# A Mamba block in a vision tower: softplus reordered, and two of eight channel tiles convolved on TensorE

### What is the reference?

```python
xn = x * jax.lax.rsqrt(jnp.mean(x * x, axis=-1, keepdims=True) + EPS) * norm_w
xz = jnp.einsum('bld,ed->ble', xn, in_proj_w)
x_inner, z = jnp.split(xz, 2, axis=-1)
xc = jnp.transpose(x_inner, (0, 2, 1))
xc = jax.lax.conv_general_dilated(xc, conv_w, window_strides=(1,), padding=[(KCONV - 1, 0)],
                                  dimension_numbers=('NCH', 'OIH', 'NCH'), feature_group_count=D_INNER)
xc = _silu(jnp.transpose(xc + conv_b[None, :, None], (0, 2, 1)))
x_ssm = jnp.einsum('bld,ed->ble', xc, x_proj_w)
dt = jax.nn.softplus(x_ssm[..., -1:] * dt_w[:, 0] + dt_b)
B_p, C_p = x_ssm[..., :STATE], x_ssm[..., STATE:2 * STATE]
def step(h, inp):                      # scanned over the tokens
    dt_t, B_t, C_t, u_t = inp
    dA = jnp.exp(dt_t[..., None] * A)
    h = dA * h + (dt_t * u_t)[..., None] * B_t[:, None, :]
    return h, jnp.sum(h * C_t[:, None, :], axis=-1) + D_param * u_t
return jnp.einsum('ble,de->bld', y * _silu(z), out_proj_w) + residual
```

### What does the change do?

Two things are changed together. Softplus: |x| is taken straight from PSUM, tile by tile; w - 1 is put by ScalarE into the buffer of the coming step sizes dt, which frees GpSimd from that subtraction and leaves it three steps, after units 10, 12 and 14 instead of four after units 9 to 12; max(x,0) is made from PSUM again by eight tile-wise operations one unit later; and the last sum is split so that the first tile is released alone. ScalarE takes the projection's result and starts softplus one unit earlier in its order, and GpSimd's addition of the residual moves from the end of a turn to the start of the next. Convolution: channel tiles 6 and 7 are copied by ScalarE from PSUM to SBUF, convolved on TensorE by four diagonal matrices each, back into the same PSUM bank, and ScalarE's SiLU reads them there. VectorE convolves the other six, and some of its side work moves between a unit's input and its scan. The first turn's data are prepared as before.

```diff
-TAP_AT, SILU_AT, TAKE_AT, STEP_AT = 5, 9, 11, 12
-LOG_AT = 9
-MEAN_OF, VAR_OF, SQUARE_AT, RESID_AT, SCALE_AT = 0, 2, 8, 13, 13
+TAP_AT, SILU_AT, TAKE_AT, STEP_AT = 5, 9, 10, 11
+LOG_AT = (10, 12, 14)
+MEAN_OF, VAR_OF, SQUARE_AT, RESID_AT, SCALE_AT = 0, 2, 8, (1, 3), 13
 CONV_AT, ADD_AT = 3, 11
+PE_TILES = PIECES[2]
+PE_CONV_AT = 3
...
-                    pe.wait_ge(conv_ready, q * ET + PIECES[j][-1] + 1)
+                    if j == 2 and not first:
+                        pe.wait_ge(pw_free, q)
+                    else:
+                        pe.wait_ge(conv_ready, dve_tiles(q) + PIECES[j][-1] + 1)
...
+
+            def conv(q):
+
+                pe.wait_ge(tap0, (q + 1) * ET)
+                for at in range(len(PE_TILES)):
+                    for s in range(KC):
+                        mm = pe.matmul(images(pw[2][:, at * MT:(at + 1) * MT])[:, :, s:TOK], diag[:, at * KC + s, :],
+                                       images(e1[:, at, :])[:, :, 0:TOK - s], start=(s == 0), stop=(s == KC - 1))
+                mm.then_inc(pe_conv, 1)
...
+                        if u == PE_CONV_AT:
+                            if first:
+                                pe.wait_ge(diag_set, len(PE_TILES) * KC)
+                            conv(g + 1)
...
+                if j == 2 and not first:
+                    n = len(PE_TILES)
+                    act.activation(e1[:, 0:n, :], pw[j][:, 0:n * MT].rearrange("p (j t) -> p j t", t=MT), ACT.Copy).then_inc(tap0, n)
+                    return
...
-            def silus(q, b):
-                act.wait_ge(conv_ready, (q + 1) * ET)
-                act.activation(xc[b][:, :, :], xc[b][:, :, :], ACT.Silu).then_inc(u_ready, 1)
+            def silus(q, b, first=False):
+                if first:
+                    act.wait_ge(conv_ready, ET)
+                    act.activation(xc[b][:, :, :], xc[b][:, :, :], ACT.Silu).then_inc(u_ready, 1)
+                else:
+                    act.wait_ge(pe_conv, q)
+                    for at, e in enumerate(PE_TILES):
+                        silu = act.activation(xc[b][:, e, :], pw[2][:, at * MT:(at + 1) * MT], ACT.Silu, bias=conv_b[:, e:e + 1])
+                    silu.then_inc(pw_free, 1)
+                    act.wait_ge(conv_ready, dve_tiles(q) + DT)
+                    act.activation(xc[b][:, 0:DT, :], xc[b][:, 0:DT, :], ACT.Silu).then_inc(u_ready, 1)
...
+                if not first:
+
+                    act.wait_ge(dt_ready, q * 2)
                 for e in range(ET):
-                    act.activation(dt[b][:, e, :], pw[1][:, 0:MT], ACT.Identity, bias=dt_b[:, e:e + 1],
-                                   scale=dt_w[:, e:e + 1]).then_inc(x_ready, 1)
-                act.wait_ge(x_ready, (q + 1) * ET)
-                if not first:
-
-                    act.wait_ge(dt_ready, q)
-                act.activation(ex[:, :, :], dt[b][:, :, :], ACT.Abs).then_inc(ln_steps, 1)
-                act.wait_ge(ln_steps, q * 5 + 1)
+                    act.activation(ex[:, e, :], pw[1][:, 0:MT], ACT.Abs, bias=dt_b[:, e:e + 1],
+                                   scale=dt_w[:, e:e + 1]).then_inc(abs_ready, 1)
+                act.wait_ge(abs_ready, (q + 1) * ET)
                 act.activation(ex[:, :, :], ex[:, :, :], ACT.Exp, scale=-1.0).then_inc(ln_steps, 1)
-                act.wait_ge(ln_steps, q * 5 + 2)
+                act.wait_ge(ln_steps, q * 4 + 1)
                 act.activation(e1[:, :, :], ex[:, :, :], ACT.Identity, bias=1.0).then_inc(ln_steps, 1)
-                act.activation(dt[b][:, :, :], dt[b][:, :, :], ACT.Relu).then_inc(ln_steps, 1)
-                act.wait_ge(ln_steps, q * 5 + 3)
-                act.activation(lp[:, :, :], e1[:, :, :], ACT.Ln).then_inc(ln_steps, 1)
+                act.wait_ge(ln_steps, q * 4 + 2)
+                act.activation(dt[b][:, :, :], e1[:, :, :], ACT.Identity, bias=-1.0).then_inc(ln_steps, 1)
+                act.activation(e1[:, :, :], e1[:, :, :], ACT.Ln).then_inc(ln_steps, 1)
+
+            def relus(q, b):
+                act.wait_ge(log_steps, q * 2 + 1)
+                for e in range(ET):
+                    act.activation(dt[b][:, e, :], pw[1][:, 0:MT], ACT.Relu, bias=dt_b[:, e:e + 1],
+                                   scale=dt_w[:, e:e + 1]).then_inc(relu_ready, 1)
...
+                    if u == 0 or u == 2:
+                        act.wait_ge(dt_ready, g * 2 + 1 + k)
...
+                        if u == STEP_AT + 1:
+                            relus(g + 1, 1 - b)
...
             def log_step(q, b, step):
 
                 if step == 0:
-                    pool.wait_ge(ln_steps, q * 5 + 5)
-                    pool.tensor_tensor(e1[:, :, :], e1[:, :, :], unit, ALU.subtract).then_inc(log_steps, 1)
+                    pool.wait_ge(ln_steps, q * 4 + 3)
+                    pool.tensor_tensor(ex[:, :, :], ex[:, :, :], dt[b][:, :, :], ALU.subtract).then_inc(log_steps, 1)
                 elif step == 1:
-                    pool.wait_ge(log_steps, q * 3 + 1)
-                    pool.tensor_tensor(e1[:, :, :], ex[:, :, :], e1[:, :, :], ALU.subtract).then_inc(log_steps, 1)
-                elif step == 2:
-                    pool.wait_ge(log_steps, q * 3 + 2)
-                    pool.tensor_tensor(lp[:, :, :], lp[:, :, :], e1[:, :, :], ALU.add).then_inc(log_steps, 1)
+                    pool.wait_ge(ln_steps, q * 4 + 4)
+                    pool.wait_ge(log_steps, q * 2 + 1)
+                    pool.tensor_tensor(e1[:, :, :], e1[:, :, :], ex[:, :, :], ALU.add).then_inc(log_steps, 1)
                 else:
-                    pool.wait_ge(log_steps, q * 3 + 3)
-                    pool.tensor_tensor(dt[b][:, :, :], dt[b][:, :, :], lp[:, :, :], ALU.add).then_inc(dt_ready, 1)
-
-            def turn(g, b, last=False, more=True):
+                    pool.wait_ge(log_steps, q * 2 + 2)
+                    pool.wait_ge(relu_ready, (q + 1) * ET)
+                    for lo, hi in ((0, 1), (1, ET)):
+                        pool.tensor_tensor(dt[b][:, lo:hi, :], dt[b][:, lo:hi, :], e1[:, lo:hi, :], ALU.add).then_inc(dt_ready, 1)
...
-                    if not last and LOG_AT <= u < LOG_AT + 4:
-                        log_step(g + 1, 1 - b, u - LOG_AT)
-                    if more and RESID_AT <= u < RESID_AT + 2:
-                        residual(g + 2, u - RESID_AT)
-
-            pool.wait_ge(pick_set, 3)
+                    if not last and u in LOG_AT:
+                        log_step(g + 1, 1 - b, LOG_AT.index(u))
+                    if not first and not last and u in RESID_AT:
+                        residual(g + 1, RESID_AT.index(u))
...
             def step_input(g, b, k):
+                if k < 2:
+                    dve.wait_ge(dt_ready, g * 2 + 1 + k)
                 if k == 0:
-                    dve.wait_ge(dt_ready, g + 1)
                     dve.wait_ge(u_ready, g + 1)
                 dve.tensor_tensor(du[k % 3], dt[b][:, k, :], xc[b][:, k, :], ALU.mult).then_inc(du_ready, 1)
...
+                    elif not last and CONV_AT <= u < CONV_AT + NP - 1:
+                        conv_piece(g + 1, 1 - b, u - CONV_AT)
+                    elif not first and ADD_AT <= u < ADD_AT + 2:
+                        add_tiles(g - 1, u - ADD_AT)
...
-                    if half == 0:
-                        if k < ET - 1:
-                            step_input(g, b, k + 1)
-                        elif not last:
-                            step_input(g + 1, 1 - b, 0)
+                    if half == 0 and k + 1 < ET:
+                        step_input(g, b, k + 1)
+                    if u == NU - 1 and not last:
+                        step_input(g + 1, 1 - b, 0)
...
                     if not last:
-                        if CONV_AT <= u < CONV_AT + NP:
+                        if CONV_AT <= u < CONV_AT + NP - 1 and half == 0:
                             conv_piece(g + 1, 1 - b, u - CONV_AT)
-                    if not first and ADD_AT <= u < ADD_AT + 2:
+                    if not first and ADD_AT <= u < ADD_AT + 2 and half == 0:
                         add_tiles(g - 1, u - ADD_AT)
...
+            for at, e in enumerate(PE_TILES):
+                for s in range(KC):
+                    dve.tensor_scalar(diag[:, at * KC + s, :], ident[:, :], conv_w[:, e, KC - 1 - s:KC - s], None, ALU.mult).then_inc(diag_set, 1)
```

More of the change, by code:

```diff
@@ L492, in mamba @@
         pick = sb("pick", [XP, P])
-        one = sb("one", [P, ET])
         xg = [sb(f"xg{i}", [P, FT, MT]) for i in range(2)]
@@ L505, in mamba @@
         e1 = sb("e1", [P, ET, MT])
-        lp = sb("lp", [P, ET, MT])
+        diag = sb("diag", [P, len(PE_TILES) * KC, P])
         xs = sb("xs", [XP, MT])
@@ L523, in mamba, with dve_tiles @@
             sem, ("u_ready", "z_ready", "xs_done", "xs_ready", "xs_out", "BC_in", "s_done"))
-        x_ready, ln_steps, log_steps, dt_ready, du_ready = map(
-            sem, ("x_ready", "ln_steps", "log_steps", "dt_ready", "du_ready"))
```

(89 more changed lines are left out.)

### What did one profiled run look like?

How to read it: one execution, slowest core, us unless ns; L and a number is a source line. 1 busy time by engine, 2 the same in 40 slices (tenths; PEclk the granted TensorE clock), 3 DMA queues, 4 the chain that set the end, 5 groups by cost and what they waited for, 6 DMA issues and landing times. The chain is left out here.

```text
span 3078.8 us, 47872 instructions
## 1 busy us (share of the span) xinstructions
PE 2499.6 (81%) x17070; PEld 2118.1 (69%) x17071; DVE 1969.0 (64%) x2723; ACT 1386.3 (45%) x3353; POOL 1234.7 (40%) x758
## 2 busy tenths in 40 slices
PE   5999996788888888888887760399999679999986
PEld 4999996788788887877876540144444357787875
DVE  7566325999999999999999452022222256677653
ACT  0332426777777777777777120011111123333432
POOL 3100003666666666666666106400000244554331
PEclk9988978899999999999999875699999887899996
DMA  5700000000000000000000006455755321111000
GB/s 208 302 1 1 1 1 29 29 29 30 29 30 29 30 29 30 29 30 29 29 29 29 7 0 199 125 187 170 245 171 181 101 59 29 51 49 31 8 8 14
DMA packets 63511, 201.49 MB, mean 65 GB/s; under 512 B 12346, under 2 KB 17594, under 8 KB 60474
## 3 DMA queue, kind: packets, MB, share of 16 engines
q1 hardware_dynamic: 25210, 96.31, 9.1%
q0 software_dynamic: 26272, 80.77, 8.2%
q10 hardware_dynamic: 11808, 21.50, 1.8%
HBM read 130.31 MB, written 68.23 MB: 64 GB/s over the span
## 5 line engine op out<-in xcount | busy, mean ns | idle before, releaser
L837 POOL TENSOR_TENSOR m_hs<-m_hs,m_BC 128x1040 f32<-128x1040 f32 x256 | 616.4, 2408 | 335.7 <-DVE m_hs L945 335.7
L757 ACT ACTIVATE m_dA<-m_dt,m_A 128x128 f32<-128x128 f32 x2048 | 616.2, 388 | 270.7 <-DVE m_hs L945 151.7
L636 PE MATMUL m_py<-m_hs,ident 128*128 128x130 f32 x4096 | 566.6, 297 | 165.8 <-POOL m_hs L837 165.7
L636 PEld LDWEIGHTS m_py<-m_hs,ident 128*128 128x128 f32 x4096 | 532.7, 209 | 185.3 <-POOL m_hs L837 182.9
L945 DVE TENSOR_TENSOR_SCAN m_hs<-m_dA,m_own 128x1040 f32<-128x1040 f32 x256 | 593.5, 2318 | 25.8 <-DVE m_own L934 16.1
L934 DVE TENSOR_TENSOR m_own<-m_BC,m_own 128x1040 f32<-128x1040 f32 x256 | 317.9, 1242 | 11.6 <-DVE m_hs L945 4.6
L588 PE MATMUL m_pw<-m_xg,m_w_in 128*128 128x130 f32 x2048 | 259.9, 285 | 46.0 <-DVE m_xc L898 34.8
L588 PEld LDWEIGHTS m_pw<-m_xg,m_w_in 128*128 128x128 f32 x2048 | 249.8, 200 | 51.3 <-DVE m_xc L898 40.0
L1376 PE MATMUL e_pG<-e_w_gu,e_xT 128*128 x656 | 235.6, 503 | 11.1 <-issue 7.2
L1356 POOL DMA_DIRECT2D e_x<-slots x80 | 43.1, 538 | 403.8 <-PE e_pX L1367 397.0
L1376 PEld LDWEIGHTS e_pG<-e_w_gu,e_xT 128*128 128x128 f32 x656 | 119.8, 192 | 91.7 <-issue 25.7
(11 more groups left out here) (274 smaller groups left out, 4602.8 us busy)
## 6 DMA issues: line engine op xcount, KB each, us to landing
m_BC<-xs SPq DMA_DIRECT2D x16, 2080.0 KB, 9.1
slots<-a_zero POOLq DMA_DIRECT2D x48, 512.0 KB, 39.1
e_w_gu<-in_gate_up_w SPq DMA_DIRECT2D x32, 768.0 KB, 5.0
e_x<-slots POOLq DMA_DIRECT2D x82, 256.0 KB, 3.0
slots<-e_y ACTq DMA_DIRECT2D x82, 256.0 KB, 2.5
e_w_d<-in_down_w SPq DMA_DIRECT2D x32, 256.0 KB, 5.6
out_h<-t_ho SPq DMA_DIRECT2D x8, 520.0 KB, 3.3
a_AT<-in_A_cols SPq DMA_DIRECT2D x8, 512.0 KB, 7.3
```

The lines of the kernel that those rows point to most:

```text
L636: mm = pe.matmul(py[k % 2][:, 0:MT], ident[:, :], hs[u % NB][:, n, :], start=False, stop=(half == 1 and n == HN - 1))
L757: act.activation(images(dA[u % NB][:, n, :])[:, :, 1:TOK], images(dt[b][:, k, :])[:, :, 1:TOK], ACT.Exp, scale=A[:, at:at + 1]).then_inc(d ...
L837: pool.tensor_tensor(hs[u % NB][:, :, :], hs[u % NB][:, :, :], BC[b][:, ST + half * HN:ST + (half + 1) * HN, :], ALU.mult).then_inc(prod_r ...
```

### What were the times without the change?

| | |
|---|---|
| median of 3 runs | 3083.64 us (3079.12 to 3083.67) |
| profiled execution | 3080.41 us, span 3078.8 us |
| busy over the span | PE 2499.6, DVE 1969.0, ACT 1386.3, POOL 1234.7 us |
| 900 to 1600 us of the span, inside the Mamba block (700 us) | DVE 653.61, PE 576.35, ACT 535.29, POOL 456.81 us busy |
| one turn, from one addition of output tiles on DVE (1020.79 us) to the next (1097.42 us) | 76.63 us |

### What happened to the run time?

Faster: a run takes 2.2% less time than it did.

| | before | changed |
|---|---|---|
| median | 3081.38 us (3079.02 to 3083.67, 4 runs) | 3012.2 us (3009.22 to 3017.36, 4 runs) |
| ratio | 1 | 0.9777 (95% interval 0.9759 to 0.9796) |
| profiled execution, span | 3080.41, 3078.8 us | 3014.59, 3013.0 us |
| first scan to last scan of the Mamba block | 512.2 to 1709.7 us | 505.7 to 1645.8 us |

A forecast was written before the change was run, and what follows sets the result against it. VectorE, busy 653.61 of 700 us, was taken to set the Mamba block's pace. Gains of 0.4, 0.9 and 2.0 make 3.3 us a turn, 50 us in fifteen, less about 2: 3036 us, range 3008 to 3072.

The forecast's parts named there:

- Convolution: VectorE loses 1.60 us of work a turn: Ahead of unit 12: six operations leave VectorE, saving 1.60 us a turn, mostly turned into longer waiting for TensorE; 0.4 counted.
- Softplus: 0.9 us a turn from the wait for the step sizes: VectorE's 1.1 us a turn wait for step sizes: tile 0 released alone, reader one unit later, 0.9 won.
- Softplus: 2.0 us a turn from the product of the step sizes (line 906): Line 906, stretched by GpSimd 3.1 us a turn: one pass fewer, spread over every second unit, gives back 2.0.
- The strongest way to the other side: Chain before unit 13: ScalarE's extra operations (2.9 us a turn) and TensorE's matmuls (1.95) outweigh 3.3 by 1.5; 3107 us; slower 0.10.
- The sum, 50 us in fifteen turns: Mamba block: convolution and softplus terms together save 3.3 us a turn, 50 us in fifteen turns.
- 2 us for the diagonals: Making the diagonal matrices once was expected to cost about 2 us, taken off the 50 us gain.

### Why was the prediction right in sum, and wrong in its terms?

The main cause of the 69 us is ScalarE's order: it copies the projection's result and starts softplus one unit earlier in its program. With those two numbers alone, in the kernel before, the time fell by 44.6 us (from 3078.22 to 3033.66, ratio 0.9853). Three things on VectorE went with them, over 10.5 turns of the kernel before and 11 of that run: its wait for TensorE's sums before the product with the gate fell from 16.6 to 3.9 us, its wait for the step sizes from 11.9 us to none, and the mean of the product that reads the step sizes from 674 to 580 ns. Together that is about 3.1 us a turn, and the first and last scan came 2.9 us a turn closer (1197.5 to 1153.8 us in fifteen turns).

With everything in the change but the convolution (also a GpSimd pass fewer, the split sum, its reader and the residual in the next turn, VectorE's side work between a unit's input and its scan) the ratio is 0.9733, some 37 us more by the difference of the ratios; 6.3 us of these lie ahead of the first scan, and the parts were not separated. The convolution on TensorE gives about 11 to 14 us of it back (0.977 and 0.9777 with it, 0.9733 without). ScalarE's order was not put back in the changed kernel, so its 44.6 us are shown for the kernel before alone.

- *Convolution: VectorE loses 1.60 us of work a turn, TensorE's chain is hardly shorter, so 0.4 us counts.* The view of where it would be absorbed was right: the wait of the product with the gate stayed (16.6 us over 10.5 turns before, 14.8 over 11 after). But the sign of the term was wrong. With the two tiles back on VectorE the kernel was faster, and of three waits of VectorE over 11 turns the one at the gate fell from 14.8 us to nothing, that for ScalarE's decays from 16.7 to 7.8, and that at the variance from 5.1 to nothing. That is 2.6 us a turn against the 1.60 us of work, a loss of 1.0; between first and last scan 1.1 a turn was measured (1140.1 against 1124.0 us). The step that failed is that TensorE's chain was summed with both parts of the change at once. ScalarE's earlier copy alone, in the kernel before, makes TensorE's spread of the step size start 10.0 us after the end of unit 5's scan (1062.18 less 1052.20 us) instead of 12.3 (1085.20 less 1072.88); the convolution puts 4.0 us on top in the turn that was read (14.0, 1052.83 less 1038.82). These 4.0 us are TensorE's wait of 2.23 us for the SiLU that frees the bank, and 1.8 us by which the matmuls right after that wait ran longer, as in six of eleven turns; the diagonal matmuls, 1.94 us, took the place of a wait for VectorE's convolution (2.06 us) and did not make TensorE later. Moving SiLU a unit earlier took the wait of 23.8 us in 11 turns from TensorE and gave ScalarE one of 49.1 us instead of 12.7, and the time stayed (ratio 0.9782).
- *Softplus: 0.9 us a turn from the wait for the step sizes, by releasing the first tile alone and reading it one unit later.* That wait went (11.9 us to none), but neither of the two was needed: with ScalarE's order alone it went as well. Moving the reader alone, in the kernel before, won only 10 us and doubled the wait for TensorE's sums (16.6 to 31.4 us): as long as GpSimd is behind, the loss turns up at another wait.
- *Softplus: 2.0 us a turn from the product of the step sizes (line 906), stretched by GpSimd.* The size was right: 674 to 412 ns, times eight, is 2.1 us a turn. The spacing of GpSimd's steps over every second unit, which the prediction gave as a part of the reason, was not it. With the steps packed into three units in a row the mean is 295 ns, and the kernel is no slower. What counts is that GpSimd is not running when the product is issued, and the one place left where it was is the split sum just ahead of it.
- *What was left out.* Two engines stood blocked for ScalarE's order in the kernel before. The prediction named TensorE's wait of 2.38 us for the copy, but put its end at nothing, as used up by the convolution. It did not name GpSimd's 5.64 us a turn for ScalarE's logarithm, with its products for TensorE's sums and the rest of softplus behind that. Over the whole span GpSimd was 40% busy, in the Mamba block 65% (456.81 of 700 us), so it did not look like a limit. ScalarE's new order cut the blocked time to 2.31 us by itself; in the changed kernel GpSimd no longer waits there. A smaller term was missing too: the scaling of the coming turn's input, which also reads two SBUF operands, fell from 1.38 to 0.67 us a turn.
- *The strongest way to the other side, that ScalarE's extra operations and TensorE's matmuls outweigh the gain.* Part of it is real: the wait for decays rose from 4.7 to 16.7 us over the stretch, and the convolution lost time. It is some 11 to 14 us against the 82 us (0.0267 of 3078) that all the rest won.
- The sum, 50 us in fifteen turns, came near the 57.4 us measured between the first and last scan by luck, because two errors were opposed: softplus was put at 2.9 us a turn, and all but the convolution brought 4.9 (first to last scan 1197.5 us before, 1124.0 with the convolution on VectorE), and the convolution was put at a gain of 0.4 and cost 1.1 (1124.0 to 1140.1 us). The 6.5 us won ahead of the first scan were not in the sum; 2 us for the diagonals had been taken off instead, and these are made while VectorE waits anyway.

### What carries over to other kernels?

Where engines work through fixed orders, look for the engines that stand blocked ahead of work that others need, however low their busy share: two numbers in ScalarE's order freed TensorE and GpSimd and won 44.6 us, while the operations taken off the busiest engine won nothing. Work moved from a busy engine to one with room is paid for in hand-overs; count the waits of the new buffer on every engine that touches it, and what a shortened chain would be worth without the move. When one wait is removed, follow the same turn to its end to see where the loss turns up again.

### What did the runs show of the hardware?

The product of two SBUF operands into PSUM (line 906, later 948) takes 0.28 us, or else it ends 0.15 to 0.17 us after a GpSimd operation that was running when it was issued. That holds for all 21 long ones between 800 and 1600 us in the kernel before and all 11 in the changed kernel; none of the short ones was issued while GpSimd ran. In the kernel before one of them took 2.46 us, from 1027.93 to 1030.39 us, while GpSimd ran this pass (timeline of POOL):

```profile
1027.85 2.38 POOL L837 TENSOR_TENSOR m_hs<-m_hs,m_BC 128x1040 f32<-128x1040 f32 x1
```

It ends at 1030.23 us. In the changed kernel the product from 1008.50 to 1009.84 us ends with GpSimd's last sum of softplus:

```profile
1007.13 2.54 POOL L871 TENSOR_TENSOR m_dt<-m_dt,m_e 128x130 f32<-128x130 f32 x2
```

That one ends at 1009.67 us. The products with an operand in PSUM (line 916, a mean of 286 ns before and 287 after) keep their length. The Trainium skill says so in "SBUF — State Buffer", section "SBUF: two separate sides": a VectorE operation with two SBUF inputs and a GpSimd operation that reads SBUF lock each other out for a whole instruction. The trace agrees, with 0.28 us undisturbed against 2.46.

In this kernel a wait of TensorE can cost more than its length. In the kernel before it had idled 2.38 us until 1085.20 us, for ScalarE's copy of the projection, and then the granted clock fell (busy time of the engines in three stretches; PEclk is the third figure from the end):

```profile
1075.00:1085.00 10.00, 7.82 (x68) 7.28 (x66) 9.70 (x10) 9.94 (x25) 5.15 (x3) 1.00 0.00 0
1085.00:1090.00 5.00, 4.80 (x27) 4.71 (x28) 4.70 (x5) 4.11 (x14) 2.55 (x2) 0.67 0.49 163
1087.00:1090.00 3.00, 3.00 (x16) 3.00 (x16) 2.70 (x3) 3.00 (x10) 1.53 (x2) 0.50 0.80 266
```

```profile
1085.58 2.83 PE L636 MATMUL m_py<-m_hs,ident 128*128 128x130 f32 x16
1088.21 6.46 PE L618 MATMUL m_pw<-m_y,m_w_out 128*128 128x130 f32 x48
```

The mean of 0.67 holds a stretch at 0.50 (1087 to 1090 us), which is the level of 1.2 GHz, where 1.00 is that of 2.4. The output projection took 6.46 us, against 5.53 for the same 48 matmuls in the changed kernel, where the spread did not wait. Not every wait does this. In the kernel before the 16 sums behind the spread took 2.83 to 3.83 us in six of ten turns, after waits of 2.23 to 2.39 us, and 2.06 in the four others, after 2.39 us in two of them and 0.94 in the other two. It is in those six that VectorE's product with the gate waited at unit 12. In the changed kernel the same sums, after nearly the same idle time, took 3.49 us in one turn and 2.06 in the next (timeline of PE):

```profile
1003.34 3.49 PE L655 MATMUL m_py<-m_hs,ident 128*128 128x130 f32 x16 [3.42 <-POOL m_hs L878]
...
1076.99 2.06 PE L655 MATMUL m_py<-m_hs,ident 128*128 128x130 f32 x16 [3.43 <-POOL m_hs L878]
```

The Trainium skill, "TensorE: Matmul & The Clock Gate", section "Part 1: The HAM clock gate (the "warmup" mystery)", tells of a clock that falls to half after idleness. The trace agrees in so far as 0.50 was granted between 1087 and 1090 us, after a wait of 2.38 us; but between 1077 and 1080 us of the changed kernel, after a longer wait of 3.43 us, 1.00 was granted, so here the length of the wait alone does not tell whether the clock falls.
